# A decoder layer on one core: every second expert tile loaded as 32 by 32 squares and turned by VectorE

### What does this kernel compute?

```python
x = hidden_states.reshape(-1, Hv)
scores = x @ gate_w.T
mult1, mult2, idx = _sparse_mixer_top2(scores, JITTER_EPS)
out = jnp.zeros_like(x)
for e in range(E):
    w_tok = mult1 * (idx[:, 0] == e) + mult2 * (idx[:, 1] == e)
    h = jax.nn.silu(x @ w1[e].T) * (x @ w3[e].T)
    out = out + w_tok[:, None] * (h @ w2[e].T)
```

### What does the change do?

For even tiles (even t, so even slots) the row is no longer loaded in one piece. SP issues four DMAs, one for each group of 32 columns: DMA j brings the 128 rows' columns 32j to 32j+31 into partitions 32j to 32j+31 of a new tile `squares`, so that partition 32j + r holds, for i = 0 to 3, the 32 numbers of row 32i + r in these columns. A fifth DMA brings the gate and the place, two numbers per row, into `row[s]`. VectorE then transposes each 32 x 32 block of the 128 x 128 numbers where it stands, with one instruction (`turn`), straight into `xT[0]`. TensorE's transpose and ScalarE's copy of even tiles go away. Odd tiles are treated as before, with one PSUM buffer instead of two. The semaphore `xT_sb` becomes two, one for each parity, and the counts of the waits follow. Otherwise the order on each engine stays.

```diff
--- before.py
+++ after.py
@@ -1337,6 +1337,7 @@
     FC = F // P
     SLOTS = 8
     HID, OUT = 2, 3
+    SQ = 32
     with ExitStack() as ctx:
         def tile(name, shape, dt=F32):
             return ctx.enter_context(nc.sbuf_tensor("f_" + name, shape, dt))
@@ -1344,6 +1345,9 @@
         def sem(name):
             return ctx.enter_context(nc.semaphore("f_" + name))
 
+
+
+        squares = [tile(f"squares{s}", [P, P // SQ, SQ]) for s in range(0, SLOTS, 2)]
         row = [tile(f"row{s}", [P, RW]) for s in range(SLOTS)]
         place = [tile(f"place{s}", [P, 1], U32) for s in range(SLOTS)]
         y = [tile(f"y{s}", [P, D]) for s in range(SLOTS)]
@@ -1355,13 +1359,15 @@
         nought, gate = tile("nought", [P, 1]), tile("gate", [P, 1])
         landed = [sem(f"landed{s}") for s in range(SLOTS)]
         scattered = [sem(f"scattered{s}") for s in range(SLOTS)]
-        x_mm, xT_sb, w13_copied, w2_copied = sem("x_mm"), sem("xT_sb"), sem("w13_copied"), sem("w2_copied")
+
+        xT_sb = [sem(f"xT_sb{p}") for p in range(2)]
+        x_mm, w13_copied, w2_copied = sem("x_mm"), sem("w13_copied"), sem("w2_copied")
         h1_mm, h3_mm, silu_done, hidden_done = (sem(n) for n in ("h1_mm", "h3_mm", "silu", "hidden"))
         y_mm, y_sb, opened = sem("y_mm"), sem("y_sb"), sem("opened")
         ps_1 = [ps[:, n, :] for n in range(2)]
         ps_3 = [ps[:, 2 + n, :] for n in range(2)]
         ps_y = [ps[:, 4 + n, 0:D] for n in range(2)]
-        ps_x = [ps[:, 6 + n, 0:P] for n in range(2)]
+        ps_x = ps[:, 6, 0:P]
         block = ctx.enter_context(nc.Block())
 
         def run(engine, body):
@@ -1373,7 +1379,14 @@
                 if (t := stage(i, 0, NT)) is not None:
                     at = sp.value_load(tile_row[0:1, bass.ds(t, 1)], min_val=0, max_val=E * ROWS)
                     need(sp, y_sb, t - SLOTS + 1)
-                    sp.dma_start(row[s][:], rows[bass.ds(at, WT), :]).then_inc(landed[s], 16)
+                    if s % 2 == 1:
+                        sp.dma_start(row[s][:], rows[bass.ds(at, WT), :]).then_inc(landed[s], 16)
+                        return
+                    part = rows[bass.ds(at, WT), :].rearrange("(i r) c -> r i c", r=SQ)
+                    for j in range(D // SQ):
+                        sp.dma_start(squares[s // 2][SQ * j:SQ * j + SQ, :, :],
+                                     part[:, :, SQ * j:SQ * j + SQ]).then_inc(landed[s], 16)
+                    sp.dma_start(row[s][:, D:RW], rows[bass.ds(at, WT), D:RW]).then_inc(landed[s], 16)
 
             run(sp, body)
 
@@ -1402,11 +1415,11 @@
         def _(pe):
             def x_transpose(t, s):
                 pe.wait_ge(landed[s], 2 * (t - s) + 16)
-                need(pe, xT_sb, t - 1)
-                nc.tensor.transpose(ps_x[s % 2], row[s][:, 0:D], consts["ident"][:]).then_inc(x_mm, 1)
+                need(pe, xT_sb[1], t - 1)
+                nc.tensor.transpose(ps_x, row[s][:, 0:D], consts["ident"][:]).then_inc(x_mm, 2)
 
             def hidden_products(j, p):
-                pe.wait_ge(xT_sb, j + 1)
+                pe.wait_ge(xT_sb[p], j - p + 2)
                 pe.wait_ge(w13_copied, j + 1)
                 need(pe, silu_done, j - 1)
                 for f in range(FC):
@@ -1433,7 +1446,7 @@
                 t, j, k = stage(i, 0, NT), stage(i, HID, NT), stage(i, OUT, NT)
                 if j is not None:
                     hidden_products(j, s % 2)
-                if t is not None:
+                if t is not None and s % 2 == 1:
                     x_transpose(t, s)
                 if k is not None:
                     output_products(k, (s + 1) % 2)
@@ -1445,7 +1458,7 @@
             def copy_xT(t, p):
                 act.wait_ge(x_mm, t + 1)
                 need(act, h3_mm, t - 1)
-                nc.scalar.copy(xT[p][:], ps_x[p]).then_inc(xT_sb, 1)
+                nc.scalar.copy(xT[p][:], ps_x).then_inc(xT_sb[p], 2)
 
             def fetch_w2(j, p):
                 at = act.value_load(tile_weights[0:1, bass.ds(j, 1)], min_val=0, max_val=(E - 1) * 3 * F)
@@ -1475,6 +1488,11 @@
                 need(dve, h3_mm, t - 1)
                 nc.vector.tensor_copy(w13[p][:].rearrange("p m f -> p (m f)"),
                                       w_all[:, bass.ds(at, 2 * F)]).then_inc(w13_copied, 1)
+
+            def turn(t, s):
+                dve.wait_ge(landed[s], 10 * (t - s) + 80)
+                need(dve, h3_mm, t - 1)
+                nc.vector.transpose(xT[s % 2][:], squares[s // 2][:].rearrange("p i c -> p (i c)")).then_inc(xT_sb[0], 2)
 
             def multiply(j, p):
                 dve.wait_ge(silu_done, j + 1)
@@ -1495,6 +1513,8 @@
                     multiply(j, s % 2)
                 if t is not None:
                     fetch_w13(t, s % 2)
+                    if s % 2 == 0:
+                        turn(t, s)
                 if k is not None:
                     scale(k, (s - OUT) % SLOTS)
 
```

### What does the profiler show before the change?

One profiled execution on the slowest core, in us unless ns is written; L12 is line 12 of the kernel. 1 busy time (PEld: TensorE's weight loads), 2 busy tenths in 40 slices (PEclk: granted clock), 3 DMA queues, 4 the chain that ended last, 5 costly groups with the idle time before them and its releaser, 6 DMA issues. The chain is left out here.

```text
span 1193.0 us, 29540 instructions
## 1 busy us (share of the span) xinstructions
PE 1029.4 (86%) x9223; PEld 761.0 (64%) x9223; DVE 839.5 (70%) x2209; ACT 749.9 (63%) x1399; POOL 585.1 (49%) x801
## 2 busy tenths in 40 slices
PE   2699999999999999867777741699999999999965
PEld 1255555555555555544555530699999999999931
DVE  1789899999899999436677775366666666666647
ACT  1688888888888888446566631355555555555526
POOL 1555555555555555002777777244444444444434
PEclk9899999999999999878778765799999999999988
DMA  3101010101010100011112112111111111111157
GB/s 74 36 10 37 10 37 9 35 9 35 9 35 9 35 0 1 1 54 36 64 61 75 42 48 63 43 50 47 47 47 45 47 47 45 47 47 44 39 177 248
DMA packets 70808, 55.09 MB, mean 46 GB/s; under 512 B 11207, under 2 KB 63569, under 8 KB 70753
## 3 DMA queue, kind: packets, MB, share of 16 engines
q1 hardware_dynamic: 50560, 33.13, 9.8%
q0 software_dynamic: 8416, 16.93, 4.3%
q10 hardware_dynamic: 11776, 4.36, 1.3%
HBM read 32.68 MB, written 22.16 MB: 46 GB/s over the span
## 5 line engine op out<-in xcount | busy, mean ns | idle before, releaser
L539 DVE SCALAR_TENSOR_TENSOR near<-ps,c_cw,near 128x512 f32<-128x512 f32 x256 | 177.3, 743 | 29.0 <-ACT near L445 29.0
L1483 DVE TENSOR_TENSOR f_hidden<-ps,f_silu 128x512 f32<-128x512 f32 x135 | 93.4, 692 | 130.9 <-ACT f_silu L1458 113.4
L1390 POOL DMA_INDIRECT results<-f_y,f_place x135 | 134.8, 998 | 33.8 <-POOL f_gate L1388 20.0
L907 POOL DMA_INDIRECT rows<-row,to x128 | 125.4, 980 | 42.4 <-issue 42.4
L305 PE MATMUL ps<-near,qT 128*64 128x512 f32 x512 | 137.7, 616 | 9.6 <-DVE near L547 9.6
L1453 ACT COPY f_w<-w_all 128x512 f32 x135 | 83.6, 619 | 97.2 <-PE ps L1428 96.2
L1414 PE MATMUL ps<-f_xT,f_w 128*128 128x128 f32 x1080 | 144.2, 277 | 0.0
L1419 PE MATMUL ps<-f_xT,f_w 128*128 128x128 f32 x1080 | 143.5, 276 | 0.0
L1428 PE MATMUL ps<-f_w,f_hidden 128*128 128x128 f32 x1080 | 142.7, 275 | 0.0
L199 POOL TENSOR_TENSOR near<-kpad,c_cw 128x1024 f32<-128x1024 f32 x64 | 121.8, 1924 | 35.9 <-ACT kpad L426 35.9
L1414 PEld LDWEIGHTS ps<-f_xT,f_w 128*128 128x128 f32 x1080 | 133.0, 194 | 0.0
(11 more groups left out here) (206 smaller groups left out, 1949.3 us busy)
## 6 DMA issues: line engine op xcount, KB each, us to landing
f_row<-rows SPq DMA_DIRECT2D x135, 65.0 KB, 1.8
c_parts<-results SPq DMA_DIRECT2D x16, 512.0 KB, 5.3
staged<-in_L_ffn_w SPq DMA_DIRECT2D x24, 256.0 KB, 4.1
x_in<-in_x SPq DMA_DIRECT2D x16, 256.0 KB, 2.9
ctx_in<-in_ctx SPq DMA_DIRECT2D x16, 256.0 KB
out<-c_done ACTq DMA_DIRECT2D x16, 256.0 KB, 5.1
results<-f_y,f_place POOLq DMA_INDIRECT x135, 2.3
rows<-row,to POOLq DMA_INDIRECT x128
```

What stands on the lines that cost most here:

```text
L539: nc.vector.scalar_tensor_tensor(out=near[half][:, :, j, :], in0=ps_k, scalar=consts["cw"][:, o, 1:2], in1=near[half][:, :, j, :], op0=ALU ...
L907: pool.indirect_dma_start(rows, bass.IndirectOffsetOnAxis(to[p][:, t, n:n + 1], 0), row[p][:, t, n, :], None).then_inc(scattered[p], 16)
L1390: pool.indirect_dma_start(results, bass.IndirectOffsetOnAxis(place[s][:, 0:1], 0), y[s][:], None, bounds_check=last_place, oob_is_err=Fals ...
L1483: nc.vector.tensor_tensor(hidden[p][:], ps_3[p], silu[p][:], ALU.mult).then_inc(hidden_done, 1)
```

### What were the times without the change?

| | before |
|---|---|
| median of 3 runs | 1196.05 us (1194.8 to 1196.31) |
| the profiled execution | 1194.72 us, of which the span from its first to its last instruction is 1193.0 us |
| TensorE busy, whole span | 1029.4 us (86%) |
| VectorE busy | 839.5 us (70%) |
| ScalarE busy | 749.9 us (63%) |
| GpSimd busy | 585.1 us (49%) |
| mean granted TensorE clock | 0.921 |
| loads of a tile, `f_row<-rows` | 135 of 65.0 KB, 1.8 us from issue to landing |

### What did the forecast say?

The prediction took TensorE's steps to bound the expert stage: -7.4 us from 67 transposes and +2.1 us at the start, everything else hidden, sum -5.3 us. From the median of 1196.05 that gave 1190.7 us, range 1187.6 to 1194.5 us.

### What happened to the run time?

Change in run time: -0.3%.

| | before | after |
|---|---|---|
| median of 8 runs each, side by side | 1195.91 us (1194.8 to 1197.42) | 1192.18 us (1191.37 to 1193.81) |
| ratio, 95% interval | | 0.997 (0.9959 to 0.998) |
| the profiled execution, its span | 1194.72, 1193.0 us | 1191.58, 1189.7 us |

The change gains 3.7 us (0.3%); 5.3 us had been forecast.

The account below looks back on a forecast made before the run.

Parts of the forecast that it names:

- TensorE's steps: Expert stage, TensorE: 67 even-tile transposes go, saving 0.11 us each, -7.4 us.
- VectorE's turn: Expert stage, VectorE: the turn takes 0.36 us in every second iteration and is hidden, cost 0.
- The packets: Steady expert stage, DMA engines: small pieces take 2.1 us of 5.47 us per pair of tiles, cost 0.
- rival (b): DMA engines, steady stage: small packets become the pace from 107 ns a piece; at 126 ns +50 us, 1248 us; 3%.
- Part 5: Start of the expert stage: tile 0's five DMAs delay the first products by 1.8 us; with the clock, +2.1 us.
- Part 3: SP's queue, steady stage: issuing five loads for one makes a pair 4.4 us against TensorE's 5.47 us, cost 0.
- A first product after 760: Start of the expert stage: sign of a wrong forecast; first products were expected near 758.2.
- The clock: Start, TensorE: if the clock's rise follows its first work, 1.1 us more of products run at half speed, 0.5 us.
- (a): SP's queue, steady stage: SP becomes the pace from 0.67 us per DMA; at 0.90 us +70 us, 1268 us; 5%.
- (c): VectorE, expert stage: it becomes the pace from a turn of 1.71 us; at 2.5 us +48 us, 1244 us; 2%.
- (e): TensorE, expert stage: each transpose's whole 0.27 us record is saved, -18.1 us, with the start 1180.0 us; 3%.
- (d): Start of the expert stage: late-landing squares eat the gain, leaving -1.9 us, 1194.1 us, no change; 8%.

Follow-up runs that it names:

- after_3: The changed kernel, unaltered, profiled a third time; its single execution took 1191.21 us.

### Why was the prediction right in sign and too large?

The direction and the range held (1192.18 us, in 1187.6 to 1194.5); the size was 3.7 us and not 5.3.

**TensorE's steps.** Forecast -7.4 us from starts, measured -7.31 us and 0.109 us a transpose. By the 275 ns that the Trainium skill, TensorE: Matmul & The Clock Gate, Part 4 (PE-mode transpose), has for a bf16 transpose in one kernel, it would have been 18 us, an estimate; the f32 record here is 0.27 us long too, but the step in a full row is 0.109 us, in three counts of transposes.

**VectorE's turn.** 0.30 us, forecast at 0.36, hidden in both. **The packets.** Forecast at 31.6 ns for a small piece; q1's 16.0% of 16 x 335 us less 8640 large packets at 31.6 ns leaves 585 us for 45,507 small packets (128 B and 8 B pieces and completion writes), 12.8 ns each on the mean. So the DMA share is 23%, under the 25 to 38% worked out. The price was too high by more than double, at no effect. The Trainium skill, DMA: Bandwidth & Descriptors, Specifications, asks for 512 B or more at line rate; by the byte the trace agrees (4.3 MB in those 585 us against 8.0 MB in 547 us before, twice as much a byte). A piece did not cost twice a large packet's time, the condition tried in rival (b), and the stretch without such pieces is as long.

**SP's queue.** Forecast 4.4 us for a pair; at the start, where it is free, it took 763.80 - 759.56 = 4.24 us, and in the loop 5.47 - 0.8 = 4.7 us. Hidden, with a margin of 0.8 us and not 1.07. That margin was real but small: it is all but gone at five tiles of eight. For one more DMA the forecast had 0.45 us of issue and 0.07 us of register work, and it takes 0.33 and 0.19 us; that both make 0.52 us is luck.

**The start.** Forecast +1.8 us of waiting, measured +2.18. From one square's DMA to the next it is (757.34 - 755.26) / 4 = 0.52 us. Part 5 took 4 x 0.45 us for tile 0's, and so left out the 0.07 us of register work that Part 3 counts with each; that is 0.28 of the 0.38 us by which the start was mis-sized. "A first product after 760" was named as a sign of error, and it came at 760.44: but 1.8 us of that is the stage's own later beginning, which the sign did not reckon with.

**The clock.** Forecast at +0.3 us in the start, on the reading that the rise follows TensorE's first work. This step was wrong. From TensorE's first work to the rise it was 6.35 us in the profile of before and 3.02 us in after_3. From the first products it was 4.78 to 5.16 us before and 2.92 to 5.93 us after, in one and the same code. On the mean the changed kernel gained (4.97 - 4.20) / 2 = 0.4 us by it. With +0.38 us in the start and -0.7 us in the clock against the forecast, the two misses cancel in good part: that the stage's -5.52 us is so near the forecast is partly luck.

**The step that failed** is an unspoken one: the sum added up the expert stage and took the rest of the span as fixed. The stage gave -5.5 us; the combine stage took back 1.36 us, 1.0 of it by the instruction packet in its first load, and the stages ahead of the expert stage 0.9 us, of which nothing can be claimed: their ends scatter by 1.9 us among the profiles of before. -5.52 + 1.36 + 0.89 = -3.27 us, which is the difference of the spans. Profiled executions are 1.9 us longer than their span after and 1.7 before, which leaves -3.1; the medians of the 8 runs say -3.7.

**The rivals.** (a), (b), (c) and (e) did not come in the changed kernel. (a) came with more tiles as squares, by the number of issues: the price of one, 0.33 us, stayed far below the 0.67 us at which it would have come here. (d) gave the start +4.5 us at landings of 5.3 us; tile 0's turn began 759.07 - 757.34 = 1.73 us after the last of its five DMAs was issued.

### What carries over to other kernels?

What an instruction costs in a full engine is the step between starts with and without it, not the length of its record; an idle copy of the instruction put back is a cheap proof. When one transfer is split into many, count the issues per iteration against the iteration on the issuing queue, with register work (here 0.52 us a DMA, 3.25 us a tile of five), and move a load to a queue with idle time before giving the gain up. For gains of a few us in a span of 1200, compare the touched stage between marks of its own, and correct it for the clock's rise, since totals carry the scatter of everything else.

### What was not expected of the hardware?

The rise of TensorE's clock from half to full speed scatters by 3 us against the first products (2.67 to 5.93 us after them, in the ten profiles of the table); against the stage's first load it came within 7.83 to 8.17 us in eight of the ten, however late TensorE's work began. Less half of the time from the first products to the rise, a stretch of 370 us repeats to 0.06 us in profiles of one kernel.

A single packet of instructions of 16 KB, 0.9 to 1.7 us long, among the packets of a 512 KB load made that load end some 1.0 us later, in each of the seven profiles that have it there.
